# The causal mask of a state-space scan's decay factors: a product in each PSUM bank, or a select by GpSimd

**Trace summary.** One profiled execution on the slowest core, in us unless ns is written; L12 is line 12 of the kernel. 1 busy time (PEld: TensorE's weight loads), 2 busy tenths in 40 slices (PEclk: granted clock), 3 DMA queues, 4 the chain that ended last, 5 costly groups with the idle time before them and its releaser, 6 DMA issues.

```text
span 2785.4 us, 51467 instructions; the slowest of 8 cores (2772.0 to 2785.4 us)
## 1 busy us (share of the span) xinstructions
PE 2630.3 (94%) x14856; PEld 1314.9 (47%) x14856; DVE 1988.7 (71%) x3475; ACT 1390.6 (50%) x2638; POOL 475.4 (17%) x984
## 2 busy tenths in 40 slices
PE   5799999999999999999999999999987999999999
PEld 2345454545545454545545454545543444444444
DVE  4457777787877778777877877787766766766765
ACT  3465656465655656464655656465653323323320
POOL 2113122221312221221312122221311000000000
PEclk9899999999999999999999999999988999999999
DMA  8765655556466656655465545545775666667553
GB/s 140 170 145 128 134 140 140 141 133 162 130 140 149 136 122 146 144 124 150 115 157 137 132 127 133 145 121 148 188 180 155 204 189 231 185 189 234 182 159 121
DMA packets 431233, 425.46 MB, mean 153 GB/s; under 512 B 328048, under 2 KB 361072, under 8 KB 421232
## 3 DMA queue, kind: packets, MB, share of 16 engines
q1 hardware_dynamic: 395680, 251.99, 34.6%
q0 software_dynamic: 35280, 170.18, 24.0%
HBM read 223.17 MB, written 159.38 MB: 137 GB/s over the span
## 4 chain that ended last, share of the span: by engine, by line
PE 78%; DVE 8%; DMA 5%; issue 5%; ACT 3%; SPq 0%; DVEq 0%; POOL 0%; ACTq 0%; POOLq 0%
PE pb L773 25%; PE pb L829 15%; PE pb L815 15%; PE pb L798 11%; DVE acc L1225 3%; PE pb L909 2%; PE pb L913 2%; DMA uF<-ut 2%; PE pb L784 1%; PE pb L927 1%; ACT acc L1010 1%; DVE mg L1318 1%; PE pb L869 1%; PE pb L865 1%; DMA sp_z<-zst 1%
## 5 line engine op out<-in xcount | busy, mean ns | idle before, releaser
L1225 DVE SCALAR_TENSOR_TENSOR acc<-xp,kfc,acc 128x512 f32<-128x512 bf16 x768 | 568.6, 750 | 140.2 <-ACT acc L1010 77.2
L773 PE MATMUL pb<-uF,wz 128*128 128x512 bf16 x2048 | 484.8, 380 | 14.2 <-ACT zst L1030 14.2
L773 PE MATMUL pb<-uF,wx 128*128 128x512 bf16 x2048 | 477.2, 381 | 12.4 <-DMA uF<-ut 6.5
L798 PE MATMUL pb<-xc,wr 128*128 128x512 bf16 x2048 | 455.5, 382 | 9.0 <-DMA wr<-sp_wbc 9.0
L815 PE MATMUL pb<-wf,xtm 128*128 128x512 bf16 x1536 | 353.3, 379 | 0.0
L773 PEld LDWEIGHTS pb<-uF,wx 128*128 128x128 bf16 x2048 | 199.9, 98 | 261.5 <-issue 27.4
L798 PEld LDWEIGHTS pb<-xc,wr 128*128 128x128 bf16 x2048 | 199.9, 98 | 248.9 <-issue 16.7
L773 PEld LDWEIGHTS pb<-uF,wz 128*128 128x128 bf16 x2048 | 197.4, 98 | 243.8 <-issue 21.1
L829 PE MATMUL pb<-wz,wx 128*128 128x512 bf16 x1024 | 227.6, 384 | 5.8 <-DVE wx L1408 5.8
L829 PE MATMUL pb<-wz,xc 128*128 128x512 bf16 x1024 | 224.8, 382 | 5.6 <-DVE xc L1408 5.6
L678 POOL TENSOR_SCALAR Sb<-S,kfc 128x512 bf16<-128x512 f32 x256 | 172.2, 689 | 276.2 <-DVE S L1365 276.2
(11 more groups left out here) (145 smaller groups left out, 3247.6 us busy)
## 6 DMA issues: line engine op xcount, KB each, us to landing
wr<-sp_wbc POOLq DMA_DIRECT2D x120, 512.0 KB, 5.1
sp_xc<-xc SPq DMA_DIRECT2D x64, 512.0 KB, 3.5
sp_z<-zst SPq DMA_DIRECT2D x128, 256.0 KB, 2.4
sp_y<-xc SPq DMA_DIRECT2D x64, 512.0 KB, 5.3
sp_x<-xb SPq DMA_DIRECT2D x16, 1024.0 KB, 4.6
wx<-sp_y POOLq DMA_DIRECT2D x8, 2048.0 KB, 8.3
wx<-sp_z POOLq DMA_DIRECT2D x8, 2048.0 KB, 12.1
xc<-sp_y POOLq DMA_DIRECT2D x8, 2048.0 KB, 8.2
```

Source lines behind the costliest of these rows:

```text
L773: mm = e.matmul(pb[:], w_[:, lo:lo + 128], uF[:, k * CH:(k + 1) * CH], start=(k == 0), stop=(k == KD - 1))
L798: mm = e.matmul(pb[:], wr[:, lo + k * 128:lo + (k + 1) * 128], xc[m % 2][:, k * CH:(k + 1) * CH], start=(k == 0), stop=(k == KI - 1))
L1225: e.scalar_tensor_tensor(out=acc[ot % 2][:], in0=xp[:, lo + k:lo + k + CH], scalar=cw[:, ot * 4 + k:ot * 4 + k + 1], in1=acc[ot % 2][:], o ...
```

**Timings so far.**

| what | value |
| --- | --- |
| time, median of 3 runs | 2794.31 us (2791.44 to 3086.45) |
| the profiled execution's own time | 2786.92 us |
| its span, slowest core | 2785.4 us (cores 2772.0 to 2785.4) |
| TensorE busy | 2630.3 us (94%), 14856 products |
| VectorE busy | 1988.7 us (71%) |
| ScalarE busy | 1390.6 us (50%) |
| GpSimd busy | 475.4 us (17%) |
| chain that ended last | PE 78%, DVE 8%, DMA 5%, issue 5%, ACT 3%, POOL 0% |

**Computes.**

```python
x = x + 0.5 * ffn(layernorm(x))          # ffn: x @ sign(weight)
x = x + attn(layernorm(x))
x = x + 0.5 * ffn(layernorm(x))

# attn, per sequence of 4096 tokens, 8 heads, state 64, head size 256
xi = silu(causal_conv(x @ Wx.T)); z = x @ Wz.T
b, c = xi @ Wb.T, xi @ Wc.T;  dt = softplus(xi @ Wdt.T + b_dt);  a = -exp(log_a)
state = exp(dt_t * a) * state + (dt_t * b_t) x_t      # scan over t
y_t   = c_t . state;  y = y + d_param * xi
out   = (groupnorm(y) * silu(z)) @ Wout.T
```

**Change tried.** The mask product of each E bank and its constant are gone; each of the bank's four products now starts its own sum. ScalarE's exponential signals a new semaphore, `ex`, which also frees the bank. GpSimd waits for the bank's four exponentials and sets the elements above the diagonal of the four 128x128 blocks of eb to zero, in place, in one instruction; it then signals `eb`, for which VectorE's step G waits.

```diff
@@ bank_free @@
     if kind == "E":
-        return "eb", 8 * r + 4 * a[2] + 4
+        return "ex", 8 * r + 4 * a[2] + 4
@@ pool_prog @@
+                elif kind == "E":
+                    _, m, su, hb = s
+                    e.wait_ge(sem["ex"], HEADS * (NSUB * m + su) + 4 * hb + 4)
+                    lo = su * 1024 + hb * 512
+                    sl = eb[:, lo:lo + 512].rearrange("p (a b) -> p a b", a=4)
+                    e.affine_select(out=sl, in_=sl, compare_op=ALU.is_ge, fill=0.0,
+                                    base=0, channel_multiplier=-1,
+                                    pattern=[[0, 4], [1, SUB]]).then_inc(sem["eb"], 1)
@@ pe_prog, E @@
                     pb = smallbank(s)
-                    e.matmul(pb[:], ident[:], bass.AP(kb, KB_AT["negr"][0], [[KB, 128], [0, 4], [1, 128]]),
-                             start=True, stop=False)
                     for hq in range(4):
                         h = hb * 4 + hq
                         mm = e.matmul(pb[:, hq * 128:(hq + 1) * 128],
                                       one_head(h),
                                       s3[:, su * SUB:(su + 1) * SUB],
-                                      start=False, stop=(hq == 3))
+                                      start=True, stop=True)
                     mm.then_inc(sem["pc"], 1)
@@ act_prog, E @@
-                                     ).then_inc(sem["eb"], 1)
+                                     ).then_inc(sem["ex"], 1)
@@ dve_prog, G @@
                     e.wait_ge(sem["pc"], NSMALL[s] + 1)
-                    e.wait_ge(sem["eb"], 8 * r + 4 * hb + 4)
+                    e.wait_ge(sem["eb"], 2 * r + hb + 1)
```

More of the change, by code:

```diff
@@ L329 @@
                      ("identf", 40)))
-KB_AT, KB = _places((("ident", 128), ("negr", 128), ("sel", HEADS), ("selg", 512)))
+KB_AT, KB = _places((("ident", 128), ("sel", HEADS), ("selg", 512)))
 def build_program():
@@ L421, in kbs @@
             return kb[0:rows, lo:lo + n]
-        ident, negr, selg = kbs("ident"), kbs("negr"), kbs("selg", RW)
+        ident, selg = kbs("ident"), kbs("selg", RW)
         identf, half = kfs("identf", RW), kfs("half")
@@ L1448, in _consts @@
     identf[RW:] = 0.0
-    negr = np.where(np.arange(128)[:, None] > np.arange(128)[None, :], -1e30, 0.0).astype(BF)
     sel = np.zeros((128, HEADS), BF)
@@ L1458, in _consts @@
     half = (np.arange(128)[:, None] // 64 == np.arange(2)[None, :]).astype(np.float32)
-    return dict(ident=ident, identf=identf, negr=negr, sel=sel, selg=selg, half=half)
+    return dict(ident=ident, identf=identf, sel=sel, selg=selg, half=half)
 def _packed(places, width, parts, dtype):
```

**Effect.** Change in run time: -0.52%.

The ratio of the time after to the time before is 0.9948, with a 95% interval of 0.9925 to 0.997: about 14.5 us saved of 2794 (2794 x 0.0052), where 26 us were forecast. The undisturbed executions of the changed kernel took 2776.52, 2778.3 and 2779.19 us; the other three of its six, in which the cores of one die had a clock 9 to 16 points lower, are left out of the ratio. The undisturbed times lie inside the forecast range of 2757 to 2785 us, 8 to 11 us above the forecast 2768; the size of the saving is what the forecast missed.

A forecast was written before the change was run, and what follows sets the result against it. TensorE was taken to set the pace where the decay factors are built (busy 19.00 of 19.00 us). Removing 120 mask products at 0.215 us gave 2794 - 26 = 2768 us, with 2757 to 2785 holding it 8 times in 10.

The forecast's parts named there:

- The price of a product: Decay-factor banks, fifteen chunks paced by TensorE: each mask product removed saves 0.21 to 0.22 us, 120 x 0.215 = 26 us.
- The last tail: Decay-factor banks of the last chunk: no product groups between them, the exponentials pace them, so no saving counted.
- The select off the path: 128 GpSimd selects, 0.6 to 1.2 us each against a bank every 1.96 us; factors needed only tens of microseconds later.
- the feared path to a slower kernel: Select over 3 us delays GpSimd's weight load; TensorE waits some 6 us per chunk beyond the saving; slower by over 2%: 0.05.
- The slack behind it: After the banks, 64 TensorE products of 13.98 us: little gain met by a waiting engine; transposes keep some slack before 1059.92.

**Why the prediction was right in direction and wrong in size.**

**The main cause.** The change took the mask product (128x512) out of each bank of decay exponents and let GpSimd mask the result. Without that product TensorE's path is 0.215 us shorter in every bank of fifteen tails: the stretch from the first bank to the c products went from 15.63 to 13.90 us in the mean of all cores, 15 x 1.73 = 26 us. About 8 us of it came back directly behind: TensorE's wait before the next x projection, most of it for the DMA transposes that feed it, rose from 5.4 to 13.4 us per core (idle time that the profile puts down to the transposes rose from 3.2 to 10.1). The mean of the core spans fell by 15.1 us: 25.1 fewer in the decay stretches (26.5 without the one core whose last tail took 17.9 us), 7.9 more in those waits, and 2.1 more in all the rest. The time of the slowest core fell by 0.52%, 14.5 us.

**The price of a product: right.** The forecast was 0.215 us for each of 120 products, 26 us. It was taken by the starts, 2.17 us from group to group, and the period became 1.95 us. The busy time of the line would have said 49 us for 128 of them.

**The last tail: right within 0.4 us.** In the last chunk no product groups stand between the banks, and nothing was counted there. The exponentials pace the banks; the stretch is 7.32 us on the slowest core in both kernels, and on most of the others it went from 7.3 to 6.9.

**The select off the path: right.** The select was to run beside TensorE's path. It was estimated at 0.6 to 1.2 us and takes 0.634 us. With the select taken out and no mask left, the kernel took 0.9961 (0.9939 to 0.9982) of the time before, as with it, and the stretch stayed at 13.90 us. The weight loads are issued 4.2 us after the c products begin, before and after, so the feared path to a slower kernel (a select of over 3 us) did not open. Its price of about 2860 us did not follow from its own terms either: 15 tails x 6 us beyond the saving would be 2884. VectorE's instructions beside the selects are no slower: bn_stats of 512 elements in these stretches (the statistics of the normalisation) takes 684 ns in both, in the mean of all cores, and the normalisation 544 and 543 ns. The Trainium skill (GPSIMD Engine Reference, Key points) says that GpSimd shares its SBUF interfaces with VectorE, with contention for VectorE instructions in a 2-port mode or with two SBUF inputs. The trace agrees where it can show it. Of the 1024 selects on the eight cores three ran beside an elementwise product of VectorE with two SBUF inputs, all in the last tail: they took 0.95, 0.96 and 1.11 us, and one of the products 1.12 instead of 0.67 us. None of the other 1021 took over 0.65 us, and three cases in the whole kernel cost nothing that the times show.

**The slack behind it: wrong.** The step that failed is that little of the gain would meet a waiting engine, which stood at nothing in the sum and measured 7.9 us per core. It rested on the c products being TensorE work too, and on "the transposes of the normalised rows keep some slack before 1059.92" (the start of the next x projection in one tail). No row was shown for that time or for a landing. In that tail the last two transposes are issued in this row of the kernel before, core 4, the first c product being at 1046.10:

```profile
1050.22 5.10 SPq L557 DMA_TRANSPOSE uF<-ut  x2
```

The last of them landed 12.7 us after the first c product, against 13.82 us of products: 1.1 us of slack, and in the mean of 112 tails 0.5 us. In 35 of the 112 the x projection was already late (by over 0.1 us); after the change it was late in 58. So there was some slack in the mean, and the step took it for enough in every tail. The transposes do move forward with the shorter stretch, but not by all of it, and there was no room for the difference:

- The last transpose is issued 0.41 us later, counted from the first c product. The last eviction before it (VectorE adding a finished PSUM bank to the residual rows) ended 0.52 us after that product, and now ends at 0.90. Some 0.21 us of this is the missing mask product itself, which stood between the last feed-forward product and the c products; the rest is that VectorE, with 12 us of work in 13.9, no longer waits for TensorE there (0.17 us in the mean of 112 tails before, never after) but runs late. Its two evictions, apart before, are one block after; before, then after:

```profile
1045.08 0.68 DVE L1212 SCALAR_TENSOR_TENSOR xb<-pb,xb 128x512 bf16<-128x512 f32 x1
1045.93 0.69 DVE L1212 SCALAR_TENSOR_TENSOR xb<-pb,xb 128x512 bf16<-128x512 f32 x1 [0.18 <-PE pb L815]
```

```profile
1031.66 1.28 DVE L1218 SCALAR_TENSOR_TENSOR xb<-pb,xb 128x512 bf16<-128x512 f32 x2
```

- It also takes 0.5 us longer to land, 8.18 against 7.66 us. Why is not settled: the kernel without any mask shows it too, so it is not the select; with the mask product back beside the select it is 7.53. The difference also stands in both pairs with the store moved (7.09 against 6.52, and 6.80 against 6.32), so the store alone does not make it. In both kernels the next weight load is issued 7.6 us after the first c product, and a later transpose has more of it beside it; that this is the reason was not tested.

That these transfers set the wait is shown from the other side. When the 1 MB store that runs beside the transposes was split, so that 768 KB of it went out earlier, the last transpose of the changed kernel took 6.80 instead of 8.18 us, the wait fell from 13.4 to 4.0 us per core, and the changed kernel took 0.99 (0.9866 to 0.9934) of the time before, where the change alone has 0.9948. The same split in the kernel before left 0.4 us of wait and a ratio of 0.9969 (0.9934 to 1.0004). By the mean span of the cores at a granted clock of 0.982 or more, the mask product was worth 25 us with the store split in both kernels (2780.0 against 2755.4 us) and 21 with the store issued wholly behind the transposes in both (2791.1 against 2770.2), where taking it out with the store as it was, and with no select, was worth 14 (2784.5 against 2770.3). The Trainium skill (DMA: Bandwidth & Descriptors, Issuing engines are not separate DMA queues) says that transfers started by the different engines run on the same 16 DMA engines and interleave. The runs with the store moved agree. The weight load that GpSimd issues 4.2 us after the first c product took 4.6 us to land instead of 5.8 when, in the changed kernel, SyncE's store was moved behind it, and the last transpose, from SyncE's own queue, got 1.1 to 1.4 us faster when less ran beside it.

**What stays open.** Of the 11.5 us missing from the forecast these waits are 8; about 3 us are not explained in full. In the mean spans they are 0.9 in the decay stretches, which is the one slow last tail, and 2.1 in all the rest: the wait for a weight load in the last tail was 2.9 us longer in the mean of the cores (30.3 against 27.4 us for the stretch before its banks), but it was 27.0 us with no mask and no select and 30.3 with both mask product and select, so it scatters by itself. And that VectorE's lateness alone does the harm was only read from the trace; it was not tried by itself.

**What to carry to other kernels.**

Price a removed product by the distance of starts, then ask of the next transfer that TensorE waits for how long before its need it lands, in many repetitions and not in one: a mean of 0.5 us of slack with a tail of late ones gives part of any saving back. When the pace-setting engine gets faster, the one just behind it (here VectorE, busy 12.7 of 15.6 us) loses its own slack, and what it issues comes later against the new need. A mask that was free of dependants for tens of microseconds could go to an idle GpSimd at no cost that these runs show; the next gain lay in the traffic beside the transposes.

**What the runs showed of the hardware that was not expected.**

- An in-place select of 128x512 bf16 on GpSimd takes 634 ns, less than its scaling of 128x512 f32 into bf16 (690 ns), and varies by 1 ns over the 128 instances of the slowest core.
- A select beside an elementwise product of VectorE with two SBUF inputs took 0.95 to 1.11 us instead of 0.634, and that product up to 1.12 instead of 0.67. This is three selects of 1024 in the changed kernel and four of 1024 with the store late; no other select of these two kernels took over 0.65 us.
- A DMA transpose of one row tile (256 KB), issued while a 1 MB store and a 512 KB load were under way, took 7.7 us to land in the mean and up to 11.5 us in the kernel before, 8.2 and up to 13.5 in the changed one; the two early ones of the same chunk, issued before the store, took 3.3 to 3.5 us.
- In the changed kernel, moving a 1 MB store 6.6 us later (from 2.1 to 8.8 us after the first c product) let it land at 16.5 instead of 6.9 us, and its own length grew from 4.8 to 7.7 us: it now met the later weight loads.
